# 64-row TensorE tiles per head, a key stack loaded through an image in memory, and a list-scheduled order of steps

## What was changed

Each head's score products use only its own 64 rows of both stacks, so the query stack has one copy of both heads; the scores of the two heads of a pair go to different banks. The self-attention maxima are grouped by head parity. The keys are stored to an image in memory that already has the layout of the stack, product by product as the parts are made, and loaded in two loads. Context steps take 512 columns instead of 1024. All steps of a norm are on VectorE, where GpSimd had the end of six of them. The plan is made by a list scheduler that keeps a clock for each engine with fixed durations per kind of step, and takes the step of the lowest rank that no other step could end ahead of. The mask is prepared at the start.

```diff
-TURNS_OF_CTX = -(-CT * 128 // TURN)
 MXW = 401
 CHUNKS = -(-NC // MXW)
+BANK = 512
...
-PRODUCT_ROWS = (0, 8, 16, 24, 40, 48)
-MAXROW, MAXPARTS = 32, 2
+PRODUCT_ROWS = (8, 16, 24, 32, 40, 48)
+MAXROW, MAXPARTS = 0, 2
...
-ON_POOL = ((3, 0), (4, 0), (6, 0), (6, 1), (7, 0), (7, 1))
...
+PIECE = 512
+CTX_PIECES = -(-CT * 128 // PIECE)
...
+PE_US = {"turn": 0.11, "query": 0.24, "self_keys": 0.24, "self_values": 0.24, "stack": 0.7, "self_stack": 1.4,
+         "max": 0.1, "self_max": 0.15, "neg": 0.07, "scores": 0.25, "values": 0.45, "spread": 1.0, "o_turn": 0.11,
+         "project": 0.24, "hidden": 0.9, "mlp_out": 0.9, "ctx_turn": 0.45, "ctx_keys": 0.87, "ctx_values": 0.9,
+         "gates": 0.46, "biases": 1.4, "take": 0}
+READ_US = {"turn": 0.3, "query": 0.6, "self_keys": 0.6, "self_values": 0.34, "stack": 0.6, "self_stack": 1.6,
+           "max": 0.48, "self_max": 0.61, "neg": 1.1, "scores": 0.95, "spread": 0.5, "o_turn": 0.3, "project": 0.25,
+           "hidden": 1.2, "mlp_out": 0.25, "ctx_turn": 0.6, "ctx_keys": 1.2, "ctx_values": 0.6, "gates": 0.5,
+           "biases": 0.5, "take": 0.4}
+TILE_FORM = {"max": "rows", "self_max": "rows", "scores": "rows", "values": "columns"}
+FORM_GAP, HOP = 0.1, 0.12
+NEWTON = 3
+SPLIT_US, NEG_US, NORM_US, TABLE_US = 0.65, 0.8, 1.3, 1.3
+KEYS_US, KEY_SPLIT_US, RESCALE_US = 14.0, 12.0, 5.0
+EXTRA_PACE = 2.6
...
+    readers = {**RING_READER, **{name: "act" for name in TURN_STEPS}, "take": "act"}
...
+    def start(step):
+
+        if any(need not in ended for need in needs(step)):
+            return None
+        free = buffers(step)
+        if free is None:
+            return None
+        ready = max([free, *(ended[need] + HOP for need in needs(step))])
+        if step[0] == "neg":
+            ready = max(ready, now["dve"] + NEG_US + HOP)
+        if step[0] in ("take", "ctx_split", "ctx_ratio", "add_bias"):
+            return max(ready, now["pe"])
+        gap = FORM_GAP if form[0] != TILE_FORM.get(step[0], "whole") else 0.0
+        return max(now["pe"] + gap, ready)
...
+    while any((any(chains), maxima, scored, summed, extras, bias_steps)):
+        options = []
+        for n, at in enumerate(chains):
             if at:
+                options.append((0, n, at))
+        if summed:
+            options.append((1, 0, summed))
+        if scored:
+            options.append((3, 0, scored))
+        if maxima:
+            options.append((1 if maxima[0][0] == "neg" else 2, 1, maxima))
+        if bias_steps:
+            options.append((4, 0, bias_steps))
+        if extras and (extras[0][1] is None or extras[0][1] in ended):
+            due = now["pe"] - last_extra[0] > EXTRA_PACE
+            options.append((-1 if due else 5, 0, extras))
+        found = []
+        for rank, n, at in options:
+            step = at[0][0] if at is extras else at[0]
+            begin = start(step)
+            if begin is not None:
+                found.append((rank, n, begin, begin + max(PE_US.get(step[0], 0.0), 0.05), step, at))
+        found.sort(key=lambda option: option[0:2])
+        chosen = next(option for option in found if all(option[2] <= other[3] for other in found))
+        step, at = chosen[4:6]
+        at.pop(0)
+        if at is extras:
+            last_extra[0] = chosen[2]
+        emit(step)
     return steps
...
+                if step in NORM_AFTER and NORM_AFTER[step][0] > 1:
+                    bias_x(*NORM_AFTER[step])
...
-        q_stack = sb("q_stack", [128, PAIRS, 2, T], BF16)
+        q_stack = sb("q_stack", [128, PAIRS, T], BF16)
...
-        k_scr = nc.dram_tensor("k_scratch", [3, 128, NC], BF16, kind="Internal").ap()
+        k_images = [nc.dram_tensor(f"k_image{u}", [len(PRODUCTS), 2 * HD, PAIRS, NCP], BF16, kind="Internal").ap() for u in STACK_OF]
...
-                sp.wait_ge(k_parts_ready, CHUNKS * (n + 1))
-                sp.dma_start(k_scr.rearrange("a p n -> p a n"), k_parts[:, :, 0:NC]).then_inc(k_stored, 16)
+                for part in range(3):
+                    if part == 0:
+                        turn_is_read(sp, last_of("ctx_keys", u))
+                    else:
+                        sp.wait_ge(k_parts_ready, 2 * n + part)
+                    for product, (_, of_key) in enumerate(PRODUCTS):
+                        if of_key == part:
+                            dst = k_images[n][product].rearrange("h a n -> a h n")
+                            sp.dma_start(dst, k_parts[:, part, :]).then_inc(k_stored, 16)
...
-                sp.wait_ge(k_stored, 16 * (n + 1))
+                sp.wait_ge(k_stored, 16 * len(PRODUCTS) * (n + 1))
                 for par in range(2):
-                    for (_, part), at in zip(PRODUCTS, PRODUCT_ROWS):
-                        p = 64 * par + at
-                        src = k_scr[part].rearrange("(a s d) n -> s d a n", s=2, d=HD)[par]
-                        sp.dma_start(stack(u)[p:p + HD, :, 0:NC], src).then_inc(k_loaded, 16)
-
-                sp.wait_ge(k_loaded, 16 * STACK_LOADS[u])
+                    p = 64 * par + PRODUCT_ROWS[0]
+                    sp.dma_start(stack(u)[p:p + HD * len(PRODUCTS)].rearrange("p a n -> p (a n)"),
+                                 k_images[n][:, par * HD:(par + 1) * HD].rearrange("m d a n -> m d (a n)")).then_inc(k_loaded[u], 16)
...
-                at = slice(c * MXW, min((c + 1) * MXW, NC))
-                turn_is_read(pool, last_of("ctx_keys", u))
-                link(pool.tensor_tensor(kf[:, at], kf[:, at], k_parts[:, 0, at], ALU.subtract))
-                link(pool.tensor_copy(k_parts[:, 1, at], kf[:, at]))
-                pool.tensor_tensor(k_parts[:, 2, at], kf[:, at], k_parts[:, 1, at], ALU.subtract).then_inc(k_parts_ready, 1)
+                _, u = step
+                for part in range(1, 3):
+                    for a in range(0, NC, TURN):
+                        at = slice(a, min(a + TURN, NCP))
+                        if part == 1:
+                            turn_is_read(pool, ("ctx_keys", u, -(-at.stop // PIECE) - 1))
+                        link(pool.tensor_tensor(kf[:, at], kf[:, at], k_parts[:, part - 1, at], ALU.subtract))
+                        ins = pool.tensor_copy(k_parts[:, part, at], kf[:, at])
+                    ins.then_inc(k_parts_ready, 1)
...
-                pe.matmul(free_bank(step)[:, 0:n], q_stack[:, pair, par, half(s)],
-                          stack(u)[:, pair, c * MXW:c * MXW + n], start=True, stop=True).then_inc(ring_full, 1)
+                rows_of = slice(64 * par, 64 * (par + 1))
+                pe.matmul(free_bank(step)[:, 0:n], q_stack[rows_of, pair, half(s)],
+                          stack(u)[rows_of, pair, c * MXW:c * MXW + n], start=True, stop=True).then_inc(ring_full, 1)
...
-                _, u, s, g, j = step
+                _, u, s, g, jj, par = step
                 keys_there(u)
                 turn_is_read(pe, ("stack", u, s, g))
-                pair, buf = GP * g + j, free_bank(step)
-                for par in range(2):
-                    ins = pe.matmul(buf[:, par * T:(par + 1) * T], q_stack[:, pair, par, half(s)], stack(u)[:, pair, 0:T],
+                buf, rows_of = free_bank(step), slice(64 * par, 64 * (par + 1))
+                for k in range(2):
+                    pair = GP * g + 2 * jj + k
+                    ins = pe.matmul(buf[:, k * T:(k + 1) * T], q_stack[rows_of, pair, half(s)], stack(u)[rows_of, pair, 0:T],
...
-                    ins = pe.matmul(buf[0:r, j * 2 * QH:(j + 1) * 2 * QH], stack(u)[:, GP * g + j, t * 128:t * 128 + r],
-                                    q_stack[:, GP * g + j, :, half(s)], start=True, stop=True, skip_group_check=True)
+                    for par in range(2):
+                        at, rows_of = (par * GP + j) * QH, slice(64 * par, 64 * (par + 1))
+                        ins = pe.matmul(buf[0:r, at:at + QH], stack(u)[rows_of, GP * g + j, t * 128:t * 128 + r],
+                                        q_stack[rows_of, GP * g + j, half(s)], start=True, stop=True, skip_group_check=True)
...
-                        at = (2 * j + par) * QH
+                        at = (par * GP + j) * QH
...
-                pairs = slice(GP * g, GP * (g + 1))
-                act.wait_ge(q_cleared, 1)
-                for par in range(2):
-                    at = slice(64 * par, 64 * (par + 1))
-                    if u == MASKED_UNIT:
-                        ins = act.activation(q_stack[at, pairs, par, half(s)], buf[at], ACT.Identity, bias=mask_one_col[at])
-                    else:
-                        ins = act.activation(q_stack[at, pairs, par, half(s)], buf[at], ACT.Copy)
-                ins.then_inc(st_read, 1)
+                dst = q_stack[:, GP * g:GP * (g + 1), half(s)]
+                if u == MASKED_UNIT:
+                    act.activation(dst, buf, ACT.Identity, bias=mask_one_col).then_inc(st_read, 1)
+                else:
+                    act.activation(dst, buf, ACT.Copy).then_inc(st_read, 1)
...
```

(94 more changed lines are left out.)

256 lines of the change are left out of this document (135 added, 121 removed).

## What the kernel has to compute

```python
# L0: single-head attention of x (256) to ctx (1601), then gated experts; returns x + delta
# L1: self-attention (unit 0), cross-attention to ctx (unit 1), MLP
# L2: self-attention (unit 2), masked cross-attention to ctx (unit 3), MLP
# L3: cross-attention to ctx (unit 4)
def mha(x, ctx, wq, bq, wk, bk, wv, bv, wo, bo, mask=None):   # H = 16 heads of HD = 8
    q = (x @ wq + bq).reshape(Bq, Nq, H, HD)
    k = (ctx @ wk + bk).reshape(Bq, Nk, H, HD)
    v = (ctx @ wv + bv).reshape(Bq, Nk, H, HD)
    scores = jnp.einsum('bqhd,bkhd->bhqk', q, k) / np.sqrt(HD)
    if mask is not None:
        scores = jnp.where(mask[:, None, None, :].astype(bool), scores, -jnp.inf)
    attn = jax.nn.softmax(scores.astype(jnp.float32), axis=-1).astype(scores.dtype)
    out = jnp.einsum('bhqk,bkhd->bqhd', attn, v).reshape(Bq, Nq, D)
    return out @ wo + bo
```

## Where the time went without the edit

| | us |
|---|---|
| time, median of 3 runs (lowest, highest) | 559.4 (556.98, 561.36) |
| span of the profiled execution, slowest core | 557.7 |
| spans of the 8 cores | 546.7 to 557.7 |
| TensorE matmul busy | 444.0 (80%) |
| VectorE busy | 321.8 (58%) |
| ScalarE busy | 306.7 (55%) |
| GpSimd busy | 87.4 (16%) |

### One profiled run, no edit

One profiled execution on the slowest core, in us unless ns is written; L12 is line 12 of the kernel. 1 busy time (PEld: TensorE's weight loads), 2 busy tenths in 40 slices (PEclk: granted clock), 3 DMA queues, 4 the chain that ended last, 5 costly groups with the idle time before them and its releaser, 6 DMA issues.

```text
span 557.7 us, 12291 instructions; the slowest of 8 cores (546.7 to 557.7 us)
## 1 busy us (share of the span) xinstructions
PE 444.0 (80%) x4866; PEld 288.5 (52%) x4866; DVE 321.8 (58%) x825; ACT 306.7 (55%) x428; POOL 87.4 (16%) x143
## 2 busy tenths in 40 slices
PE   0899796677678888788747768798897889888986
PEld 0557675545434545555435446455564556555554
DVE  4273356653486868631135438678885587668810
ACT  0331335555225666668525554566568766866585
POOL 5634006630000042220000000600002002200000
PEclk9999877968678999979856689899999999999999
DMA  7950000455100004450000000055500000000000
GB/s 196 321 173 0 1 0 1 122 61 71 17 0 2 2 1 121 74 109 26 1 2 0 2 1 1 10 128 68 65 2 3 1 1 2 1 2 2 7 2 6
DMA packets 7783, 22.41 MB, mean 40 GB/s; under 512 B 926, under 2 KB 3551, under 8 KB 7154
## 3 DMA queue, kind: packets, MB, share of 16 engines
q1 hardware_dynamic: 7728, 21.62, 17.8%
HBM read 17.79 MB, written 3.82 MB: 39 GB/s over the span
## 4 chain that ended last, share of the span: by engine, by line
PE 57%; DVE 12%; ACT 10%; DMA 10%; issue 6%; POOL 4%; SPq 1%; ACTq 0%
PE ob L1077 14%; PE ring L1034 12%; PE st L1056 11%; DMA k_stack<-k_scratch 6%; DVE chunk_max L1492 5%; PE st L782 5%; ACT probs L1288 3%; DMA ctx_rows<-in_ctx 2%; PE st L808 2%; PE ring L782 2%; PE st L816 1%; ACT q_stack L1281 1%; PE ob L921 1%; PE st L799 1%; PE ring L844 1%
## 5 line engine op out<-in xcount | busy, mean ns | idle before, releaser
L1492 DVE TENSOR_REDUCE chunk_max<-ring 128x1 f32<-128x401 f32 (+1 forms) x384 | 197.5, 567 | 60.9 <-PE ring L1034 55.3
L1288 ACT ACTIVATE probs<-st 128x1024 f32<-128x1024 f32 (+1 forms) x172 | 174.3, 1023 | 69.1 <-PE st L1056 67.8
L1034 PE MATMUL ring<-k_stack,q_stack 128*128 128x401 bf16 (+1 forms) x384 | 111.8, 345 | 14.3 <-DMA k_stack<-k_scratch 5.4
L1077 PE MATMUL ob<-probs,v_ones 128*16 128x128 f32 (+1 forms) x2752 | 112.9, 284 | 9.3 <-ACT probs L1288 4.4
L1056 PE MATMUL st<-q_stack,k_stack 128*128 128x256 bf16 (+1 forms) x624 | 94.9, 276 | 3.0 <-ACT q_stack L1281 1.1
L1077 PEld LDWEIGHTS ob<-probs,v_ones 128*16 128x16 f32 (+1 forms) x2752 | 62.6, 98 | 51.9 <-issue 32.3
L1056 PEld LDWEIGHTS st<-q_stack,k_stack 128*128 128x128 bf16 (+1 forms) x624 | 58.4, 99 | 29.4 <-issue 9.8
L1034 PEld LDWEIGHTS ring<-k_stack,q_stack 128*128 128x128 bf16 x384 | 29.7, 98 | 51.3 <-issue 39.4
L746 POOL TENSOR_TENSOR kf<-kf,k_parts 128x401 f32<-128x401 f32 (+1 forms) x12 | 11.4, 951 | 228.5 <-ACT k_parts L1146 228.5
L1281 ACT ACTIVATE q_stack<-ring 8x512 bf16<-8x512 bf16 x40 | 23.5, 588 | 25.1 <-PE ring L1049 24.7
L782 PE MATMUL st<-parts,const_bits 128*128 128x128 bf16 x336 | 29.6, 259 | 5.6 <-DVE parts L1519 3.4
(11 more groups left out here) (189 smaller groups left out, 518.8 us busy)
## 6 DMA issues: line engine op xcount, KB each, us to landing
k_stack<-k_scratch SPq DMA_DIRECT2D x36, 200.1 KB
k_scratch<-k_parts SPq DMA_DIRECT2D x3, 1200.8 KB, 5.3
main_weights<-in_weights_main SPq DMA_DIRECT2D x1, 2304.0 KB, 22.0
const_bits<-in_const_bits SPq DMA_DIRECT2D x1, 1536.0 KB, 26.5
k_stack<-in_weights_proto SPq DMA_DIRECT2D x1, 1408.0 KB, 17.5
k_stack<-in_weights_sequence SPq DMA_DIRECT2D x1, 1284.5 KB, 13.4
k_stack<-in_fixed_rows SPq DMA_DIRECT2D x6, 200.2 KB
ctx_rows<-in_ctx SPq DMA_DIRECT2D x1, 768.0 KB
```

Of the source, the lines that this page charges most:

```text
L1034: pe.matmul(free_bank(step)[:, 0:n], q_stack[:, pair, par, half(s)], stack(u)[:, pair, c * MXW:c * MXW + n], start=True, stop=True).then_i ...
L1077: ins = pe.matmul(ob[32 * j:32 * j + VW, half(par)], vx[VALUES_OF[u]][0:r, t, 2 * (GP * g + j) + par, :], probs[0:r, PROBS_AT[made] % 2, a ...
L1288: act.activation(p[0:r, :], buf[0:r, :], ACT.Exp, scale=SCALE8).then_inc(st_read, 1)
L1492: dve.tensor_reduce(chunk_max[:, j, par, c:c + 1], buf[:, 0:min(MXW, NC - c * MXW)], AX.X, ALU.max).then_inc(ring_read["dve"], 1)
```

## Forecast, written ahead of the run

TensorE was taken as the fullest engine in the cross-attention that sets the time, with VectorE the bound after relief. Minus 32, 20, 12 and 5 us, the rest cancelling, summed to minus 69: 490 us, range 462 to 518.

## Timing with the edit

Slower: a run takes 1.7% more time than it did.

The kernel after takes 569.91 us (median of 4 runs, 569.3 to 579.14) against 560.38 us before; the ratio is 1.0167, 95% interval 1.0087 to 1.0247. It is slower, where 490 us was forecast. The profiled execution has a span of 567.9 us and a time of 569.65 us; the spans of its eight cores have a median of 564.6 us, those of before 553.7 us. "Median core" is the median span of the eight cores, over all executions that count; it is 564.4 us for the kernel after.

What follows compares the result with a forecast made beforehand.

Steps and rivals of the forecast that it cites:

- the fullest engine: In the cross-attention stages TensorE is busy 74.35 us of 85 and 84.94 of 95, above VectorE and ScalarE.
- 64-row tiles at best halve its 206.7 us of score products: Cross-attention: a pair's two heads run side by side in different banks; TensorE's 159.3 us in two stretches become about 122.
- 32 and 20 us of the cross-attention: Two profiled stretches: 180 us become about 148, minus 32; the remaining cross-attention, about 140 us, gives 20.
- VectorE was then to be the bound: In the two cross-attention stretches, VectorE's unchanged 129.5 us bounds once TensorE's 159.3 us become about 122.
- the way to the other side: Pairs do not overlap, narrow products double 624 wide ones, TensorE's clock is 0.80: about 580 us; slower had chance 0.03.
- The ranked list order: Self-attention and MLP stretches, where no engine is full: the order fills waits, minus 12 us.
- One image and two loads: Key stack before unit 1: its wait of 5.36 us is removed, minus 5 us.
- Smaller pieces and the norms on VectorE: Smaller context pieces and norms moved back to VectorE: their effects cancel.

## Review

### Why the prediction was wrong

The kernel was forecast to be 69 us faster and became about 9 us slower. The main cause of the slowdown is the new order of the steps, in two places, and not the 64-row products. With the list order kept and only two entries of its plan changed, the kernel ran at 0.9747 of the time before (0.9619 to 0.9874), and the median span of its eight cores was 546.4 us instead of 564.4. One entry is the duration of a norm: the plan has 1.55 us for the addition to x and the norm, the trace shows 3.2. That entry alone took 14 us off the median core and brought TensorE's idle time before it transposes the normalized x from 33.4 to 11.1 us. The other lets the values of unit 1 be made inside unit 0, where ScalarE waited 10.95 us for GpSimd: moving them alone took off about 7 us. These sizes are taken across chips; on one chip each, the ratios to before are 0.9878 with the norm's entry alone and 1.0081 with the values' alone, where the kernel after has 1.0167. That the gain stayed away is a second matter: the 64-row products, forecast to give 52 us in the cross-attention, gave at most 5.

- The prediction took TensorE as the fullest engine and let 64-row tiles at best halve its 206.7 us of score products, for 32 and 20 us of the cross-attention. This is the term that was mis-sized most. The products for the weights fell from 94.9 to 67.1 us, those for the maxima from 111.8 only to 110.0: together 29.6 us, not 103. Part of this is the clock, but at full clock it is much the same: in one steady job the products for the weights took 5.4 us instead of 7.6, those for the maxima 10.7 instead of 11.3. Two products for maxima that stand together can overlap wholly, 0.34 us for both instead of 0.52, but one alone takes 0.33 us with 64 rows as with 128. The order puts many of them alone between other products, and of two that stand together the second often started later; with VectorE's reductions shortened, five of ten such twos overlapped wholly instead of two of nine. The Trainium skill, "TensorEngine Tiling (Array Packing)", section "Theoretical Speedup", gives up to 2 times for a contract dimension of at most 64; here the tiles issued eight at a time got 94.9/67.1 = 1.4 times and the products for the maxima 111.8/110.0 = 1.02.
- VectorE was then to be the bound. With the new order kept and the products put back to 128 rows, the time was 1.0143 of before, with 64 rows 1.0167; by the median core, on different chips, 569.3 and 564.4 us. All 64-row products together gave between nothing and 5 us. At full clock one steady job fell from 23.5 to 22.1 us. The next engine was close indeed, but it was not the whole reason: with VectorE's reductions shortened, 64 rows gave 2.3 us a job and still only 7 us of the whole.
- The clock was named only in the way to the other side, which had a chance of 0.03, and it did move. That way had the direction right, but not its reason: it let the pairs not overlap at all, and the products for the weights did. The mean granted clock of the cores went from about 0.90 with 128-row products to 0.85 with 64-row ones under the list order, and from 0.91 to 0.82 under the old one, and TensorE's busy time stayed at 444 us although 30 us of score products had gone. In the stretch of the first maxima of unit 1 the clock was 0.80 to 0.89 on the eight cores before and 0.58 to 0.73 after. The Trainium skill, "TensorE: Matmul & The Clock Gate", section "What's actually happening", says that the throttled state is the default and activity releases it; the traces go the same way, in that the kernels with 128-row products had 0.90 and 0.91 and their twins 0.85 and 0.82. How many microseconds this took is not settled: extra products that were to hold the clock up in that stretch raised its median over the cores from 0.69 to 0.83, and the kernel became 8 us slower; they take TensorE's time themselves, and the run does not tell the two apart.
- The ranked list order was to fill waits, for 12 us. The sign was wrong for the order as it was planned. It cost the median core 12.0 us against the old order with 128-row products and about 9 with 64-row ones. That a list scheduler is only as good as its durations was not considered; the diff stated a norm of 1.3 us. With the two entries changed the same scheduler gained: 546.4 us against 556.5 for the kernel before on the same chip.
- One image and two loads were to remove the wait for the key stack, for 5 us. The wait is gone, but nothing of the 5 us reached the end: unit 0 ended 4.5 to 16 us later on the eight cores. With order and products both undone and the image kept, the wait was gone as well, and the median core took 557.3 us against 557.6 before on the same chip.
- Smaller pieces and the norms on VectorE were to cancel. The same pair of numbers bears this out for all of the rest together. In the order of before, the norm on VectorE cost little; it hurt through the list order that took it for shorter.

### What to carry to other kernels

A schedule computed from durations has to be checked against the trace it produces: an in-order engine turns an entry that is too short into a wait of all that stands behind it. Here 1.55 us planned for an addition and norm of 3.2 us cost about 14 us. Row tiles pay only where products of both row groups are issued together and both banks are free; a product that stands alone takes as long as before. When TensorE is given less to do, look at the granted clock beside the busy time before counting the difference as a gain.

### What the hardware showed that was not expected

TensorE's busy time was the same to 0.1 us with 28 us less of score tiles. In part the rest ran at a lower clock: the products with the values, which the change leaves as they are, took 118.1 us instead of 112.9, while at full clock one of them takes 275 ns with 64-row score products as with 128-row ones. In part it is the change itself: the context's keys, now in pieces of 512 columns, took 13.1 us instead of 9.3, and 13.2 with order and score products undone at a mean clock of 0.91. The two were not told apart further.

And VectorE's one-column steps of a norm stretched to the length of GpSimd's instruction beside them while GpSimd split the keys (VectorE's rows and GpSimd's rows of the kernel after):

```profile
84.89 2.01 DVE L1383 SCALAR_TENSOR_TENSOR guess<-rstd,guess 128x1 f32<-128x1 f32 x1
...
90.02 1.92 DVE L1379 SCALAR_TENSOR_TENSOR rstd<-guess,rstd 128x1 f32<-128x1 f32 x1
```

```profile
84.77 2.12 POOL L792 TENSOR_TENSOR kf<-kf,k_parts 128x1024 f32<-128x1024 f32 x1 [34.02 <-ACT k_parts L1188]
...
89.94 1.99 POOL L792 TENSOR_TENSOR kf<-kf,k_parts 128x1024 f32<-128x1024 f32 x1
```

Elsewhere the same steps take 0.22 and 0.16 us. The Trainium skill, "SBUF — State Buffer", section "SBUF: two separate sides", calls the port pair that the two engines share an exclusive lock for a whole instruction; the trace agrees, 2.01 us beside 2.12 and 1.92 beside 1.99, each ending with GpSimd's instruction. The split now has pieces of 1024 columns instead of 401, so each such block is longer. That it is part of unit 0's later end (the second half's norm ended at 93.1 us, before at 90.1) is read from the trace and was not tried by itself.
